# First attention: loads, statistics and weight splits inside the engine programs, inverse deviations on GpSimd batch by batch

### What is the reference?

```python
x = x + _L0_xattn_ref(_layernorm(x), ctx_512, Wq, Wkv_expand, Wout)   # 16 heads of 32, causal
x = x + _L0_ffn_ref(_layernorm(x), W1, W2)
x = x + _L1_xattn_ref(_layernorm(x), ctx_512, ...)
x = x + _L1_ffn_ref(_layernorm(x), router_w, down_w, up_w)

def _layernorm(x, axis=-1, eps=1e-05):
    m = jnp.mean(x, axis=axis, keepdims=True)
    v = jnp.var(x, axis=axis, keepdims=True)
    return (x - m) / jnp.sqrt(v + eps)

def _L0_xattn_ref(q, latent_kv, Wq, Wkv_expand, Wout):
    qp = q @ Wq.T
    k, v = jnp.split(latent_kv @ Wkv_expand.T, 2, axis=-1)
    # per head: scores = qh kh^T / sqrt(32), causal mask, softmax, times vh
    return out @ Wout.T
```

### What was edited?

The two blocks ahead of the attention are gone; their work stands in the attention's own engine programs. SyncE issues all loads, the first two tiles of x ahead of the rest and the query weight in four parts. VectorE takes the statistics batch by batch, normalises batch 0 itself and makes the residues of the query and key weights; GpSimd makes the inverse deviations of each batch by a power and one Newton step, the residue of the value weight, and that of the output weight in four parts between the slots of batch 0. The order of the steps in batch 0 is new on TensorE, and the 4 MB load of w1 for the next stage waits until the raw weights, which lie in its place, are used up.

```diff
-BEGIN0 = ["lnt0", "lnt1", "proj0", "proj1", "lnt0+", "lnt1+"]
-FIRST0 = ["S0", "proj2'", "proj3'", "lnt0+", "v0'", "v1'", "proj0"]
+BEGIN0 = ["lnt0", "lnt1", "proj0", "proj1"]
+FIRST0 = [["S0", "proj2'", "proj3'", "lnt0~", "lnt1~", "v0'", "v1'"],
+          ["S1", "proj0", "proj1", "T0"],
+          ["S2", "v0", "pv0", "proj2", "T1"],
+          ["S3", "lnt0+", "lnt1+", "v1", "pv1", "proj3", "T2"]]
...
-                    for i, hi in enumerate((wq_h, wkv_h, wo_h)):
-                        act.wait_ge(w_in[i], DMA)
-                        act.activation(hi[:], raws[i], ACT.Copy).then_inc(split_hi, 1)
...
-                    for g in range(TILES // XG):
-                        dve.wait_ge(x_in[g], DMA)
-                        for t in range(XG * g, XG * g + XG):
-                            dve.bn_stats(stats[:, t, :], X[:, t, :])
-                        if g < len(los):
-                            hi, lo = los[g]
-                            dve.wait_ge(split_hi, g + 1)
-                            dve.tensor_tensor(lo[:], raws[g], f32(hi[:]), ALU.subtract)
-                    dve.drain()
-                    for t in range(TILES):
-                        dve.bn_aggr(mv[:, t, :], stats[:, t, :])
-
-        inverse_deviations(nc, "as", mv, rstd, scale=SCALE)
...
+        wq_raw, wo_raw = (store.place(name, at, [P, DC, D]) for name, at in (("wq0_raw", 0), ("wo0_raw", 3)))
+        wkv_raw, maskf = store.place("wkv0_raw", 2, [P, 2 * D]), store.place("mask_raw", 5, [P, P])
+        var, sq, power = m.sb("var", [P, TPB]), m.sb("sq", [P, TPB]), m.sb("power", [P, TPB])
+        first_stats = m.sb("first_stats", [P, TILES, 6])
+        loads = [(0, 1), (1, 2)] + [(TPB * b, TPB * b + TPB) for b in range(1, B)]
...
+                load_x(0)
+                load_x(1)
+                sp.dma_start(ident[:, :], io["ident"]).then_inc(ident_in, DMA)
+                for c in range(DC):
+                    sp.dma_start(wq_raw[:, c, :], wq[:, c, :]).then_inc(wq_in[c], DMA)
+                load_context(0)
+                for i in range(2):
+                    half = slice(i * D, (i + 1) * D)
+                    sp.dma_start(wkv_raw[:, half], io["wkv0"][:, half]).then_inc(wkv_in[i], DMA)
+                sp.dma_start(maskf, io["mask"]).then_inc(mask_in, DMA)
+                load_x(2)
+                sp.wait_ge(ctx_in, DMA)
+                load_context(1)
+                for i in range(3, len(loads)):
+                    load_x(i)
+                sp.dma_start(wo_raw, wo).then_inc(wo_in, DMA)
+                sp.wait_ge(ctx_in, 2 * DMA)
+                load_context(2)
+                sp.wait_ge(ctx_in, 3 * DMA)
+                load_context(3)
+                sp.wait_ge(wq_lo, DC)
+                sp.wait_ge(k_lo, 1)
+                sp.wait_ge(v_lo, 1)
+                sp.wait_ge(masked, 1)
+                sp.wait_ge(wo_lo, DC)
+                sp.dma_start(w1_raw, io["w1"].rearrange("(c p) n -> p c n", p=P)).then_inc(w1_in, DMA)
+                for b in range(4, B):
+                    sp.wait_ge(ctx_in, b * DMA)
+                    load_context(b)
...
+                    if b == 0:
+                        pe.wait_ge(ident_in, DMA)
+                        pe.wait_ge(y0_ready, 1)
+                    else:
+                        pe.wait_ge(y_ready, (b - 1) * TPB + i + 1)
...
+                        if b == 0:
+                            pe.wait_ge(wq_lo, DC)
...
+                for c in range(DC):
+                    act.wait_ge(wq_in[c], DMA)
+                    act.activation(wq_h[:, c, :], wq_raw[:, c, :], ACT.Copy).then_inc(wq_hi, 1)
                 split_y(0, 0)
                 split_y(0, 1)
-                split_context(1)
+                split_context(0)
+                for i in range(2):
+                    half = slice(i * D, (i + 1) * D)
+                    act.wait_ge(wkv_in[i], DMA)
+                    act.activation(wkv_h[:, half], wkv_raw[:, half], ACT.Copy).then_inc(wkv_hi, 1)
...
+                def split_wo(c):
+                    pool.wait_ge(wo_hi, c + 1)
+                    pool.tensor_tensor(wo_l[:, c, :], wo_raw[:, c, :], f32(wo_h[:, c, :]), ALU.subtract).then_inc(wo_lo, 1)
+
+                def deviations(b):
+
+                    tiles = slice(b * TPB, b * TPB + TPB)
+                    pool.wait_ge(measured, b + 1)
+                    pool.tensor_scalar(var[:, :], mv[:, tiles, 1], EPS, None, ALU.add)
+                    pool.drain()
+                    pool.tensor_tensor(rstd[:, tiles], var[:, :], power[:, :], ALU.pow)
+                    pool.drain()
+                    pool.tensor_tensor(sq[:, :], rstd[:, tiles], rstd[:, tiles], ALU.mult)
+                    pool.drain()
+                    pool.tensor_tensor(sq[:, :], sq[:, :], var[:, :], ALU.mult)
+                    pool.drain()
+                    pool.tensor_scalar(sq[:, :], sq[:, :], -0.5 * SCALE, 1.5 * SCALE, ALU.mult, ALU.add)
+                    pool.drain()
+                    pool.tensor_tensor(rstd[:, tiles], rstd[:, tiles], sq[:, :], ALU.mult)
+                    return pool.drain()
+
+                pool.memset(power[:, :], -0.5)
+                deviations(0).then_inc(rstd0_ready, 1)
+                pool.wait_ge(y0_ready, 1)
+                pool.wait_ge(ident_in, DMA)
+                pool.tensor_copy(identb[:, :], ident[:, :])
+                pool.wait_ge(mask_in, DMA)
+                pool.tensor_copy(maskb[:, :], maskf)
+                pool.drain().then_inc(masked, 1)
+                pool.wait_ge(wkv_hi, 2)
+                pool.tensor_tensor(wkv_l[:, D:2 * D], wkv_raw[:, D:2 * D], f32(wkv_h[:, D:2 * D]), ALU.subtract).then_inc(v_lo, 1)
+                deviations(1)
+                normalise_y(1, 0)
+                normalise_y(1, 1)
                 for b in range(B):
                     normalise(b, 0)
+                    if b == 0:
+                        deviations(2)
+                        normalise_y(2, 0)
+                        normalise_y(2, 1)
                     normalise(b, 1)
-                    normalise_y(b + 3, 0)
+                    if b == 0:
+                        for c in range(DC):
+                            split_wo(c)
+                    if b + 3 < B:
+                        deviations(b + 3)
+                    if b > 0:
+                        normalise_y(b + 3, 0)
                     normalise(b, 2)
-                    normalise_y(b + 3, 1)
+                    if b > 0:
+                        normalise_y(b + 3, 1)
                     normalise(b, 3)
...
+                def first_statistics(i):
+                    dve.wait_ge(x_in[i], DMA)
+                    for tile in range(*loads[i]):
+                        dve.bn_stats(first_stats[:, tile, :], X[:, tile, :])
+
+                def measure(b):
+
+                    dve.drain()
+                    for tile in range(b * TPB, b * TPB + TPB):
+                        dve.bn_aggr(mv[:, tile, :], first_stats[:, tile, :])
+                    dve.drain().then_inc(measured, 1)
+
+                first_statistics(0)
+                first_statistics(1)
+                measure(0)
+                dve.wait_ge(rstd0_ready, 1)
+                for i in range(TPB):
+                    last = dve.tensor_scalar(y[:, i, :], X[:, i, :], mv[:, i, 0:1], rstd[:, i:i + 1], ALU.subtract, ALU.mult)
+                last.then_inc(y0_ready, 1)
+                for c in range(DC):
+                    dve.wait_ge(wq_hi, c + 1)
+                    dve.tensor_tensor(wq_l[:, c, :], wq_raw[:, c, :], f32(wq_h[:, c, :]), ALU.subtract).then_inc(wq_lo, 1)
                 split_y(0, 0)
                 split_y(0, 1)
-                split_context(1)
+                split_context(0)
+                dve.wait_ge(wkv_hi, 1)
+                dve.tensor_tensor(wkv_l[:, 0:D], wkv_raw[:, 0:D], f32(wkv_h[:, 0:D]), ALU.subtract).then_inc(k_lo, 1)
+                first_statistics(2)
+                measure(1)
                 split_proj(0, 0)
+                first_statistics(3)
+                measure(2)
...
+                        first_statistics(4)
+                        measure(3)
...
+                        first_statistics(7)
+                        measure(6)
+                    if b == 1:
+                        first_statistics(8)
+                        measure(7)
```

More of the change, by code:

```diff
@@ L161, in steps_of_layer0 @@
     for x in BEGIN0:
-        kind, i = x.rstrip("'+0123"), int(x.strip("'+")[-1])
-        yield kind, int("+" in x), i
+        yield x.rstrip("0123"), 0, int(x[-1])
     for b in range(B + 1):
-        slots = [END0] if b == B else [FIRST0] + STEPS0[1:] if b == 0 else STEPS0
+        slots = [END0] if b == B else FIRST0 if b == 0 else STEPS0
         for slot in slots:
             for x in slot:
-                kind, i = x.rstrip("'+0123"), int(x.strip("'+")[-1])
-                own = b + (1 if kind in ("proj", "v") else 0) + (2 if "+" in x else 0) - (1 if "'" in x else 0)
```

(90 more changed lines are left out.)

8 lines of the change are left out of this document (removed).

### What did one profiled run look like?

How to read it: one execution, slowest core, us unless ns; L and a number is a source line. 1 busy time by engine, 2 the same in 40 slices (tenths; PEclk the granted TensorE clock), 3 DMA queues, 4 the chain that set the end, 5 groups by cost and what they waited for, 6 DMA issues and landing times. The chain is left out here.

```text
span 1140.4 us, 20554 instructions
## 1 busy us (share of the span) xinstructions
PE 987.2 (87%) x7516; PEld 776.8 (68%) x7516; DVE 766.9 (67%) x1656; ACT 652.9 (57%) x1687; POOL 264.7 (23%) x224
## 2 busy tenths in 40 slices
PE   0789999997308999876899999899999999999587
PEld 0678888886203555443788888788887888888475
DVE  5466776665576999625676767567675767777466
ACT  2477777766366888644554555445554555455275
POOL 0555556434013433011001010010101001000381
PEclk9999999999758999998999999999999999999798
DMA  6400000000409100051000000000000000000012
GB/s 244 162 7 6 7 6 7 1 2 2 148 22 299 30 1 1 1 204 38 20 1 20 1 20 2 3 20 1 20 1 4 18 1 1 1 1 2 0 38 112
DMA packets 19816, 41.92 MB, mean 37 GB/s; under 512 B 1024, under 2 KB 4352, under 8 KB 19200
## 3 DMA queue, kind: packets, MB, share of 16 engines
q1 hardware_dynamic: 17072, 32.14, 8.7%
q10 hardware_dynamic: 2640, 8.39, 1.9%
HBM read 36.33 MB, written 4.19 MB: 36 GB/s over the span
## 5 line engine op out<-in xcount | busy, mean ns | idle before, releaser
L1304 ACT ACTIVATE c_h<-c_bank_b 128x512 fp32r<-128x512 f32 x64 | 38.2, 597 | 155.5 <-PE c_bank_b L1236 155.5
L526 POOL TENSOR_TENSOR a_probs<-a_probs,a_inv 128x256 f32<-128x256 f32 (+1 forms) x128 | 102.6, 827 | 106.1 <-DVE a_inv L584 106.1
L1318 ACT ACTIVATE probs<-c_score,c_neg_max 128x256 f32<-128x256 f32 x256 | 119.1, 480 | 13.6 <-DVE c_neg_max L1379 13.6
L1092 POOL TENSOR_TENSOR c_ctx_raw<-c_ctx_raw,c_table 128x1024 f32<-128x1024 f32 x8 | 19.1, 2381 | 450.8 <-PE c_bank_b L1236 365.9
L434 ACT ACTIVATE a_probs<-a_s,a_neg_max 128x128 f32<-128x128 f32 (+1 forms) x256 | 104.0, 433 | 26.6 <-DVE a_neg_max L572 26.0
L1369 DVE TENSOR_TENSOR c_l<-c_bank_b,c_h 128x512 fp32r<-128x512 f32 x64 | 44.3, 691 | 100.9 <-ACT c_h L1304 100.9
L1309 ACT ACTIVATE c_pT_h<-c_turn 128x512 fp32r<-128x512 f32 x128 | 69.9, 596 | 60.7 <-PE c_turn L1226 60.7
L44 PE MATMUL c_acc<-VO_h,c_l 128*128 128x512 f32 x256 | 100.8, 394 | 1.9 <-DVE c_l L1369 1.9
L46 PE MATMUL c_acc<-VO_h,c_h 128*128 128x512 f32 x256 | 100.5, 392 | 0.0
L45 PE MATMUL c_acc<-VO_l,c_h 128*128 128x512 f32 x256 | 100.0, 391 | 0.0
L1379 DVE TENSOR_REDUCE c_neg_max<-c_score 128x2 f32<-128x512 f32 x128 | 82.0, 682 | 7.1 <-PE c_score L1215 7.1
(11 more groups left out here) (252 smaller groups left out, 2837.2 us busy)
## 6 DMA issues: line engine op xcount, KB each, us to landing
g_x<-in_x ACTq DMA_DIRECT2D x4, 1024.0 KB, 15.7
w_raw<-in_w ACTq DMA_DIRECT2D x1, 4096.0 KB, 14.3
w_raw<-in_w SPq DMA_DIRECT2D x4, 1024.0 KB, 9.2
wq<-in_wq SPq DMA_DIRECT2D x1, 4096.0 KB, 24.0
c_ctx_raw<-in_ctx SPq DMA_DIRECT2D x8, 512.0 KB, 3.6
wo<-in_wo SPq DMA_DIRECT2D x1, 4096.0 KB, 14.2
out<-g_x SPq DMA_DIRECT2D x16, 256.0 KB, 2.1
aw_raw<-in_wq SPq DMA_DIRECT2D x1, 1024.0 KB, 7.5
```

Source lines behind the costliest of these rows:

```text
L526: last = pool.tensor_tensor(p, p, inv[:, pair, q, :].unsqueeze(2).broadcast_to([P, 2, (q + 1) * P]), ALU.mult)
L1318: last = act.activation(probs[p % 2][:, i, :], score[h][:, t, :], ACT.Exp, bias=neg_max[:, i:i + 1], accum_out=sums[:, i:i + 1])
```

### How fast was the old version?

| | before |
|---|---|
| median of the runs | 1141.57 us |
| time of the profiled execution | 1142.28 us |
| its span in the profile | 1140.4 us |
| PE busy | 987.2 us (87%) |
| DVE busy | 766.9 us (67%) |
| ACT busy | 652.9 us (57%) |
| POOL busy | 264.7 us (23%) |

### Did it help?

The kernel now needs 1.6% less time.

The changed kernel took 1124.42 us (median of 4 runs, 1120.03 to 1127.68) against 1142.07 us of the kernel before in the same comparison (1141.57 to 1142.78): a ratio of 0.9843, 95% interval 0.9808 to 0.9877, so 17.6 us less. Its runs spread over 7.7 us; those of the kernel before spread over 1.2 us here, and over 6.5 (1140.52 to 1146.97 us) in the comparison with the first four experiments.

A forecast was written before the change was run, and what follows sets the result against it. TensorE was taken to bound the first attention once it runs; its idle time was to fall from 40.2 to about 22.5 us (12.5 at the start, 10 in batch 0), 17.7 less, giving 1124.0 us, range 1115.0 to 1133.0.

The forecast's parts named there:

- the chain on GpSimd: Ahead of the first turn of y: six small operations on GpSimd for the deviations, put at 3 us.
- the sum: TensorE's idle time in the first 160 us falls from 40.2 to about 22.5 us, 17.7 less.
- its 10 us in batch 0: Batch 0: new idle time on TensorE, 10 us, because the turned probabilities wait on GpSimd's order.
- idle time of 12.5 us at the start: Start: first turn at about 10.5 us, then about 2 us more for query weight residue and split of y.
- 17.7: First 160 us: the fall of TensorE's idle time in us, taken as the kernel's gain.
- The GpSimd argument: Batch 0: GpSimd's probabilities, three pairs of y, three chains and five residues take some 40 us for a stretch of 30.
- VectorE's added statistics: Batch 0: ten tiles at 0.62 us each fit in VectorE's free 8.6 us of 30.
- The way to a slower kernel: Batches 0 to 4: chains of about 10 us hold TensorE, 7 us times four, ending near 1152 us; slower given 0.05.
- The delayed load of w1: Load for the next stage: though delayed, it still has most of the attention to land; no later stage changes.

The follow-up runs named there:

- the first four experiments: Changed kernel with all statistics first (1142.52 us), output weight's residues behind batch 0 (1127.12), GpSimd's chains twice in batches 1 to 7 (1129.24), or w1 loaded late (1124.83).

### Why was the prediction right, and which of its terms were off?

The change was forecast to take the kernel from 1141.57 to 1124.0 us, in a range of 1115 to 1133; it measured 1124.42, ratio 0.9843 (0.9808 to 0.9877).

1. **The main cause is the early start of TensorE.** Before, it waited 33.08 us for the first normalised tile, because all sixteen tiles had to be measured, all weights split and all deviations made; after the change it begins at 9.07 us. The forecast said 10.5, from 4 us of loads, 2 of statistics, 3 of the chain on GpSimd and 1.5 of normalisation. Measured were 3.54 for the loads, 1.7 for statistics and aggregates, 2.5 for the chain (its power 0.72) and 1.0 for the normalisation. With the statistics of all tiles put back ahead of batch 0, and nothing else, the first turn came at 27.02 us and the kernel took 1142.52 us, ratio 0.9994 (0.9972 to 1.0016): no gain showed, and by the interval at most 3.2 us can be left of it. That kernel still had its first scores 8.1 us earlier than the kernel before, but only 0.8 us of this was left at the third slot of batch 1 (its S2, slots being counted from 0). Dropping the separate blocks, dropping the square root's table load and moving the chain to GpSimd thus bring nothing that shows without the early start.

2. **That part of the lead comes back in batch 0 was forecast; that the sum came out so close is partly luck.** In the profiles the lead over the kernel before is 26.0 us when the first scores are ready and 14.8 us at the third slot of batch 1, so 11.2 us come back; from there both kernels do the same work in the same time (1048.90 and 1049.22 us). The forecast called its 10 us in batch 0 new idle time, but added them up as if they were all the idle time there. The kernel before already idled about 4.7 us behind its first scores (40.2 less 33.08 ahead of the first turn and 2.36 between that and the first scores), and the sum left this out; with it, the forecast would have been about 1128.6 us. As it was added up, idle time of 12.5 us at the start and 10 in batch 0 was forecast, and 10.6 and 9.6 were measured. Against the 1.9 us gained at the start stands the clock in batch 0, about 4.6 us that had no term. So the two profiles differ by 14.5 us, not 17.7. The medians differ by 17.6; that forecast and median agree within 0.4 us, where the runs spread over 7.7, is luck.

3. **What the 10 us consist of was only half right.** They were put down to new idle time of TensorE behind an overloaded GpSimd. Between the first scores and the third slot of batch 1, new idle time was 5.3 us (9.57 against 4.26). The remaining 5.85 us are longer busy time. The granted clock is 0.91 in that stretch where it was 1.00, worth about 4.6 us by an estimate from its windows, and eight turned blocks that used to stand ahead of the first scores now stand behind them. The forecast had no term for the clock. Therefore the idle time of the first 160 us fell more than was said, from 40.2 to 20.84 us and not to 22.5, while the profiled span fell by 14.5 us only. Whether the other runs lost as much there is not shown: they had a mean granted clock of 0.954 to 0.956, the profiled one 0.950.

4. **The GpSimd argument itself was too coarse.** The forecast added up its work in batch 0 to 40 us for a stretch of 30. That work was busy for 37.2 us, near what was said, but it lay in the 48.4 us from its first residue (13.06 us) to the end of the y of batch 3 (61.46 us), and GpSimd waited in between. Moving the residues of the output weight out of that stretch changed nothing in the time (ratio 0.9843 again), and doing the chains of deviations twice, 5.3 us more, lengthened the stretch by 1.8 us. The longest single hold of TensorE there was one place in GpSimd's order: the y of batch 3 stood behind the last probabilities of batch 0, and TensorE waited 2.71 us for it. With the residues moved away, GpSimd stood idle 7.87 us for inverse sums, made that y only afterwards, and TensorE still waited 2.59 us. With that y also moved ahead, the wait went and the stretch shrank from 55.01 to 51.51 us. In the measured time this does not stand out (0.9832, interval 0.9806 to 0.9858, against 0.9843).

5. **VectorE's added statistics were said to fit in its free time.** Nearly: with them taken out of batch 0 TensorE idled 2.3 us less in that same stretch (7.29 against 9.57), in one execution of each kernel.

6. **The way to a slower kernel did not occur.** It needed chains of about 10 us on GpSimd; a chain takes 2.5 us. The delayed load of w1 was also harmless, as forecast: issued behind the last context load it left the time at 0.9836 (0.9816 to 0.9855).

Of GpSimd's residues, the Trainium skill, page "GPSIMD Engine Reference", section "Engine selection", states that operations with two inputs run about two times slower there than on VectorE. This trace agrees: the residue of half the key and value weight took 1.54 us on GpSimd and that of the other half 0.68 us on VectorE.

What stays open: the 5.9 us of idle time that remain in that stretch with the y moved ahead, against 4.26 before, were not taken apart further, and which waits make the clock fall was not settled. With products that nobody reads put into two of the waits, the granted clock from 30 to 75 us was 0.96 and not 0.89, and the third slot of batch 1 came 2.8 us earlier. But with only the residues of the output weight moved, the wait of 2.59 us for the y was followed by no fall; and in the changed kernel none followed a wait of 2.02 us, while with nothing but the load of w1 issued later one followed the same wait, of 1.99 us (0.50 from 48 to 50 us). The traces show one execution of each kernel.

### What carries over to other kernels?

Before the first batch only what the first batch needs should stand ahead of it: here fourteen tiles' statistics and their loads were worth all of the 17.6 us that shows. Expect part of the lead to come back in the first batch, where the work that was moved now stands: here 11.2 us of 26.0. There, look at the order of each engine before its load: an engine that is busy two thirds of the time (GpSimd here, 38.2 of 56.57 us) can hold the others by one operation behind the wrong wait. And count the clock: a stretch with new holes may run its busy time slower as well. Here the idle time of the first 160 us fell by 19.3 us and the span by 14.5, so idle time alone overstated the gain.

### What did the runs show of the hardware?

TensorE's first products came at about half the later rate in both kernels, whenever they came. In the changed kernel those of 128x256 start 0.21 us apart from 12.6 us on and 0.12 us apart from about 17.5 us on:

```profile
17.01 0.41 PE L46 MATMUL a_work<-a_yT_h,wq_h 128*128 128x256 f32 x1
17.23 0.41 PE L44 MATMUL a_work<-a_yT_h,wq_l 128*128 128x256 f32 x1
...
17.63 0.28 PE L46 MATMUL a_work<-a_yT_h,wq_h 128*128 128x256 f32 x1
17.75 0.28 PE L44 MATMUL a_work<-a_yT_h,wq_l 128*128 128x256 f32 x1
```

In the kernel before they start 0.21 us apart up to 42.3 us and then 0.12:

```profile
41.88 0.41 PE L45 MATMUL a_work<-a_yT_l,wq_h 128*128 128x256 f32 x1
42.10 0.41 PE L46 MATMUL a_work<-a_yT_h,wq_h 128*128 128x256 f32 x1
...
42.51 0.28 PE L45 MATMUL a_work<-a_yT_l,wq_h 128*128 128x256 f32 x1
42.63 0.28 PE L46 MATMUL a_work<-a_yT_h,wq_h 128*128 128x256 f32 x1
```

This is read from the starts: the column of the granted clock has 1.00 in these windows (from 9.07 to 20.11 us in the changed kernel, from 33.08 to 46.09 us before), so by itself it does not show the slow start. The slow stretch is about as long at both starts, 8.4 us behind the first turn in the changed kernel and 9.2 us in the one before, so it makes little of the difference.

The Trainium skill, page "TensorE: Matmul & The Clock Gate", section "What's actually happening", states that the lower rate is the default and that activity releases it; the starts of the products agree in both kernels.

The unchanged part of the program behind the third slot of batch 1, with the same 6966 products, took 1047.01 us in the profile of the kernel whose waits were filled with products that nobody reads, and 1056.15 us in that of the kernel with the y of batch 3 moved ahead. Of these 9.1 us, 7.0 are longer busy time of TensorE (942.64 against 935.64 us), and the mean granted clock of the two executions was 0.953 and 0.946. That spread, 0.9%, was larger than what any of the changes inside batch 0 moved there (3.5 us at most), so those could be read from the places of the slots in the traces and not from the times.
